# Embedding that ends group by group, and norms whose moments run a group ahead

## The edit

The embedding does its first three chunks for all groups, and then, for each group in turn, the last three. In both norms the moments of a group stand ahead of the scaling of an earlier one on VectorE, with two buffers for mean, variance and reciprocal root. The transposes of the first norm are interleaved with the rope inputs in a new order. In the attention loop, the scaling of the second norm moves to two groups later, behind `softmax_back`; its transpose moves behind `probs_T`, and ScalarE's copies follow.

```diff
--- before.py
+++ after.py
@@ -18,6 +18,7 @@
 S = SIDE * SIDE + 1
 T = B * S
 KC_TOK = CIN * PATCH * PATCH // 128
+KC_OPEN = 3
 DC = D // 128
 H, DK = 16, 16
 QR = 32
@@ -180,9 +181,9 @@
         oT = part(2 * 2 * ROWS).rearrange("p (g a r) -> p g a r", g=2, a=2)
         xn = sb("xn", [128, 2, D])
         stats = sb("stats", [128, 6])
-        mv = sb("mv", [128, 2])
-        rs = sb("rs", [128, 1])
-        veps, nhalf = sb("veps", [128, 1]), sb("nhalf", [128, 1])
+        mv = sb("mv", [128, 2, 2])
+        rs = sb("rs", [128, 2, 1])
+        veps, nhalf = sb("veps", [128, 2, 1]), sb("nhalf", [128, 1])
 
         red = sb("red", [128, 3, H])
         top = sb("top", [128, 2, FH, TOPK])
@@ -321,9 +322,9 @@
 
                 r = GROUPS[gi][1] * S
                 pool.wait_ge(var_ready, i + 1)
-                nc.gpsimd.tensor_scalar(veps[0:r, :], mv[0:r, 1:2], EPS, None, ALU.add).then_inc(pool_chain, 1)
+                nc.gpsimd.tensor_scalar(veps[0:r, i % 2, :], mv[0:r, i % 2, 1:2], EPS, None, ALU.add).then_inc(pool_chain, 1)
                 pool.wait_ge(pool_chain, i + 2)
-                nc.gpsimd.tensor_tensor(rs[0:r, :], veps[0:r, :], nhalf[0:r, :], ALU.pow).then_inc(rstd_ready, 1)
+                nc.gpsimd.tensor_tensor(rs[0:r, i % 2, :], veps[0:r, i % 2, :], nhalf[0:r, :], ALU.pow).then_inc(rstd_ready, 1)
 
             for gi in range(NG):
                 rstd(gi, gi)
@@ -439,11 +440,12 @@
                                ps[:, 6, 0:256].rearrange("p (a r) -> p a r", a=2)[:, :, 0:r]).then_inc(oT_ready, 1)
                 if gi >= NG - 2:
                     gated_copy(2 * (gi - NG + 2) + 1)
-                if gi >= 1:
-                    hn_copy(gi - 1)
+                if gi >= 2:
+                    hn_copy(gi - 2)
                 if gi + 2 < NG:
                     exponentials(gi + 2)
 
+            hn_copy(NG - 2)
             hn_copy(NG - 1)
 
             act.wait_ge(s_zero, 2)
@@ -485,32 +487,39 @@
 
                 dve.wait_ge(*newest[0])
 
-            norms = [0]
-
-            def norm(rows, src, dst, then):
-
-                norms[0] += 1
+            def moments(i, rows, src):
+
                 behind()
                 chain(nc.vector.bn_stats(stats[0:rows, :], src))
                 behind()
-                chain(nc.vector.bn_aggr(mv[0:rows, :], stats[0:rows, :]), var_ready)
-                dve.wait_ge(rstd_ready, norms[0])
-                behind()
-                chain(nc.vector.tensor_scalar(dst, src, mv[0:rows, 0:1], rs[0:rows, :],
+                chain(nc.vector.bn_aggr(mv[0:rows, i % 2, :], stats[0:rows, :]), var_ready)
+
+            def scaled(i, rows, src, dst, then):
+
+                dve.wait_ge(rstd_ready, i + 1)
+                behind()
+                chain(nc.vector.tensor_scalar(dst, src, mv[0:rows, i % 2, 0:1], rs[0:rows, i % 2, :],
                                               ALU.subtract, ALU.mult), then)
-
 
             dve.wait_ge(ld_pos, 16 * 2)
             chain(nc.vector.tensor_tensor(posful[0:ROWS, :], posful[0:ROWS, :], addend[0:ROWS, :], ALU.add))
+
+            def token_norm(gi):
+
+                r = GROUPS[gi][1] * S
+                if gi >= 2:
+                    dve.wait_ge(pe_xn, gi - 1)
+                scaled(gi, r, h[0:r, gi, :], xn[0:r, gi % 2, :], xn_ready)
 
             for gi, (b0, n) in enumerate(GROUPS):
                 r = n * S
                 dve.wait_ge(pe_emb, gi + 1)
                 behind()
                 chain(nc.vector.tensor_tensor(h[0:r, gi, :], ps[0:r, gi, 0:D], posful[0:r, :], ALU.add))
-                if gi >= 2:
-                    dve.wait_ge(pe_xn, gi - 1)
-                norm(r, h[0:r, gi, :], xn[0:r, gi % 2, :], xn_ready)
+                moments(gi, r, h[0:r, gi, :])
+                if gi >= 1:
+                    token_norm(gi - 1)
+            token_norm(NG - 1)
 
             cosb = con[:, C_COS:C_COS + S].unsqueeze(1).unsqueeze(1).broadcast_to([128, 2, B // 2, S])
             sinb = con[:, C_SIN:C_SIN + S].unsqueeze(1).unsqueeze(1).broadcast_to([128, 2, B // 2, S])
@@ -587,9 +596,14 @@
                 dve.wait_ge(pe_wo, gi + 1)
                 behind()
                 chain(nc.vector.tensor_tensor(h[0:r, gi, :], ps[0:r, 7, 0:D], h[0:r, gi, :], ALU.add), h_ready)
+                moments(NG + gi, r, h[0:r, gi, :])
+
+            def hidden_norm(gi):
+
+                r = GROUPS[gi][1] * S
                 if gi >= 2:
                     dve.wait_ge(pe_hn, gi - 1)
-                norm(r, h[0:r, gi, :], xn[0:r, gi % 2, :], hn_ready)
+                scaled(NG + gi, r, h[0:r, gi, :], xn[0:r, gi % 2, :], hn_ready)
 
             def gated_rest(u):
 
@@ -608,14 +622,18 @@
             softmax_front(1)
             for gi in range(1, NG):
                 softmax_back(gi)
+                if gi >= 2:
+                    hidden_norm(gi - 2)
                 if gi + 1 < NG:
                     softmax_front(gi + 1)
                 else:
                     gated_rest(0)
                     gated_rest(1)
                 hidden(gi - 1)
+            hidden_norm(NG - 2)
             hidden(NG - 1)
             gated_rest(2)
+            hidden_norm(NG - 1)
             gated_rest(3)
             for groups in (range(NG - 1), range(NG - 1, NG)):
                 dve.wait_ge(hnT_ready, 2 * (groups.stop))
@@ -784,20 +802,32 @@
                               ident[0:r, 0:r])
                 last.then_inc(done, 1)
 
-            for k in range(KC_TOK):
-                pe.wait_ge(ld_x[k], 16)
-                pe.wait_ge(ld_wtok[k], 16)
-                for gi, (b0, n) in enumerate(GROUPS):
-                    r = n * S
-                    last = mm(ps[0:r, gi, 0:D], patchT[:, k, b0 * S:b0 * S + r], wtok[:, k, :],
-                              start=(k == 0), stop=(k == KC_TOK - 1))
-                    if k == KC_TOK - 1:
-                        last.then_inc(pe_emb, 1)
-            pe.wait_ge(ld_con, 16)
-            for gi in range(NG - 1):
+            def embed(gi, k):
+                b0, n = GROUPS[gi]
+                r = n * S
+                return mm(ps[0:r, gi, 0:D], patchT[:, k, b0 * S:b0 * S + r], wtok[:, k, :],
+                          start=(k == 0), stop=(k == KC_TOK - 1))
+
+            def tokens_T(gi):
                 if gi >= 2:
                     pe.wait_ge(xnT_ready, gi - 1)
                 rows_T(gi, xn_ready, 6 + gi % 2, pe_xn)
+
+            for k in range(KC_OPEN):
+                pe.wait_ge(ld_x[k], 16)
+                pe.wait_ge(ld_wtok[k], 16)
+                for gi in range(NG):
+                    embed(gi, k)
+            for k in range(KC_OPEN, KC_TOK):
+                pe.wait_ge(ld_x[k], 16)
+                pe.wait_ge(ld_wtok[k], 16)
+            for gi in range(NG):
+                for k in range(KC_OPEN, KC_TOK):
+                    last = embed(gi, k)
+                last.then_inc(pe_emb, 1)
+            pe.wait_ge(ld_con, 16)
+            for gi in range(3):
+                tokens_T(gi)
 
             def rope_input(t, a, odd):
                 base = (D, 0)[t]
@@ -807,15 +837,18 @@
                 return last
 
             pe.wait_ge(ld_qkv, 16)
+            pe.wait_ge(xnT_ready, 3)
             for odd in range(2):
                 rope_input(0, 0, odd)
-            pe.wait_ge(xnT_ready, NG - 2)
-            rows_T(NG - 1, xn_ready, 6 + (NG - 1) % 2, pe_xn)
+            tokens_T(3)
+            tokens_T(4)
+            pe.wait_ge(xn_ready, NG)
             rope_input(1, 0, 0)
+            tokens_T(5)
+            rope_input(1, 0, 1)
             pe.wait_ge(xnT_ready, NG)
             rope_input(0, 1, 0)
             rope_input(0, 1, 1).then_inc(pe_qk, 1)
-            rope_input(1, 0, 1)
             rope_input(1, 1, 0)
             rope_input(1, 1, 1).then_inc(pe_qk, 1)
 
@@ -870,8 +903,6 @@
                 pe.wait_ge(pT_ready, gi + 1)
                 if gi >= 1:
                     pe.wait_ge(oT_ready, gi)
-                if gi >= 2:
-                    pe.wait_ge(hnT_ready, 2 * (gi - 1))
                 for i in range(n):
                     for c in range(PAIRS):
                         p0 = 32 * (c % 4)
@@ -881,6 +912,10 @@
                                   pT[0:2 * S, gi % 2, c, i * S:(i + 1) * S], start=True, stop=True,
                                   tile_position=(0, p0))
                 last.then_inc(pe_o, 1)
+
+            def hidden_T(gi):
+                pe.wait_ge(hnT_ready, 2 * gi)
+                rows_T(gi, hn_ready, 6, pe_hn, 256)
 
             def project(gi):
                 r = GROUPS[gi][1] * S
@@ -919,14 +954,14 @@
 
             for gi in range(NG):
                 probs_T(gi)
+                if gi >= 2:
+                    hidden_T(gi - 2)
                 if gi + 2 < NG:
                     scores(gi + 2)
                 attend(gi)
                 project(gi)
-                if gi >= 1:
-                    rows_T(gi - 1, hn_ready, 6, pe_hn, 256)
```

(4 more changed lines are left out.)

## What the kernel has to compute

```python
h = tokens(x, W, b, class_token, pos_emb)             # patch matmul of depth 768, plus position
h = h + attention(layernorm(h), w_qkv, w_o)           # 16 heads of 16, rope on q and k, causal
h = h + ffn(layernorm(h), ...)                        # top-8 product-key experts plus a gated MLP

def layernorm(x):
    m, v = mean(x, -1), var(x, -1)
    return (x - m) / sqrt(v + 1e-5)
```

## Baseline

| what | before |
| --- | --- |
| median of 3 runs | 287.52 us (286.29 to 287.82) |
| the profiled execution | 288.25 us, its span 286.5 us |
| TensorE matmul busy | 251.3 us (88%) |
| VectorE busy | 180.9 us (63%) |
| ScalarE busy | 57.3 us (20%) |
| GpSimd busy | 47.3 us (17%) |
| mean granted TensorE clock | 0.946 of full speed |
| chain that ended last | TensorE 50%, VectorE 38%, issue 4%, GpSimd 3% |

### Profiler output for the unedited kernel

One profiled execution on the slowest core, in us unless ns is written; L12 is line 12 of the kernel. 1 busy time (PEld: TensorE's weight loads), 2 busy tenths in 40 slices (PEclk: granted clock), 3 DMA queues, 4 the chain that ended last, 5 costly groups with the idle time before them and its releaser, 6 DMA issues.

```text
span 286.5 us, 4830 instructions
## 1 busy us (share of the span) xinstructions
PE 251.3 (88%) x1956; PEld 206.0 (72%) x1956; DVE 180.9 (63%) x461; ACT 57.3 (20%) x104; POOL 47.3 (17%) x65
## 2 busy tenths in 40 slices
PE   3995199588866689999999989989989999999996
PEld 2563167367755348888988989978868888888764
DVE  0005518978677642999999999889995867522100
ACT  1100000834334314222412273400000000000000
POOL 4002312700211152222504252000000000000000
PEclk9998569999997569999999999999999999999999
DMA  7950000013000036206113460030000000000000
GB/s 259 383 191 0 0 2 0 1 46 105 24 26 21 22 93 201 74 1 201 58 37 94 135 196 21 0 87 0 2 0 18 2 18 2 0 18 2 18 0 11
DMA packets 14805, 16.99 MB, mean 59 GB/s; under 512 B 848, under 2 KB 12992, under 8 KB 14784
## 3 DMA queue, kind: packets, MB, share of 16 engines
q1 hardware_dynamic: 13776, 15.70, 16.9%
q10 hardware_dynamic: 1008, 1.00, 1.0%
HBM read 15.48 MB, written 1.21 MB: 58 GB/s over the span
## 4 chain that ended last, share of the span: by engine, by line
PE 50%; DVE 38%; issue 4%; POOL 3%; ACT 2%; DMA 1%; DVEq 0%
PE ps L1018 22%; PE ps L981 9%; PE ps L792 6%; PE ps L1040 5%; DVE topi L666 3%; DVE big L765 3%; PE ps L805 3%; DVE top L663 3%; PE ps L1015 2%; PE ps L937 2%; POOL rs L326 2%; DVE big L524 2%; DVE stats L494 2%; DVE red L566 2%; DVE big L580 2%
## 5 line engine op out<-in xcount | busy, mean ns | idle before, releaser
L1018 PE MATMUL ps<-ue,big 128*128 128x256 f32 (+1 forms) x320 | 72.3, 381 | 1.4 <-DVE big L765 1.4
L1018 PEld LDWEIGHTS ps<-ue,big 128*128 128x128 f32 (+1 forms) x320 | 57.3, 182 | 12.0 <-DVE big L765 1.8
L981 PE MATMUL ps<-hn_hi,de_hi 128*128 128x296 f32 x128 | 40.7, 318 | 2.0 <-ACT big L466 1.1
L765 DVE TENSOR_TENSOR big<-ps,big 128x1024 f32<-128x1024 f32 (+1 forms) x19 | 22.7, 1197 | 26.9 <-PE ps L1040 26.2
L981 PE MATMUL ps<-hn_lo,de_hi 128*128 128x296 f32 x128 | 38.4, 300 | 0.0
L981 PE MATMUL ps<-hn_hi,de_lo 128*128 128x296 f32 x128 | 38.2, 299 | 0.0
L466 ACT ACTIVATE big<-ps 128x592 f32<-128x592 f32 x32 | 21.1, 665 | 44.5 <-PE ps L981 44.4
L981 PEld LDWEIGHTS ps<-hn_hi,de_hi 128*128 128x128 f32 x128 | 24.1, 188 | 4.5 <-DVE actT L712 1.9
L981 PEld LDWEIGHTS ps<-hn_lo,de_hi 128*128 128x128 f32 x128 | 24.1, 188 | 1.2 <-issue 1.2
L981 PEld LDWEIGHTS ps<-hn_hi,de_lo 128*128 128x128 f32 x128 | 24.1, 189 | 0.0
L792 PE MATMUL ps<-big 128*111 128x256 f32 (+1 forms) x72 | 20.1, 431 | 4.5 <-DMA big<-in_w_tok 4.5
(11 more groups left out here) (113 smaller groups left out, 345.7 us busy)
## 6 DMA issues: line engine op xcount, KB each, us to landing
de<-in_down_t SPq DMA_DIRECT2D x16, 256.0 KB, 2.8
ue<-in_up_e SPq DMA_DIRECT2D x4, 1024.0 KB, 6.1
big<-in_patches SPq DMA_DIRECT2D x6, 296.0 KB, 5.2
big<-in_w_tok ACTq DMA_DIRECT2D x6, 128.0 KB, 5.4
big<-in_w_qkv SPq DMA_DIRECT2D x1, 768.0 KB, 8.7
h_scratch<-big SPq DMA_DIRECT2D x5, 111.0 KB
late<-in_keys_bd SPq DMA_DIRECT2D x1, 512.0 KB, 9.8
downT<-in_wdown_t SPq DMA_DIRECT2D x1, 512.0 KB, 9.2
```

The lines of the kernel that those rows point to most:

```text
L765: chain(nc.vector.tensor_tensor(dst, pv, dst, ALU.mult), g_ready)
L981: last = mm(ps[:, 2 + 2 * (e % 2) + a, 0:HALF], half[:, (e // 2) % SPLITS, k, own], src[:, k, a * HALF:(a + 1) * HALF], start=(n == 0), st ...
L1018: last = mm(acc, sil[:, e, j * 128:j * 128 + Q * v], ue[:, e, :], start=False, stop=(e == EX - 1))
```

## Timing with the edit

Faster: a run takes 4.2% less time than it did.

The changed kernel takes 275.28 us (median of 4 runs, 274.63 to 276.26) against 287.62 us (4 runs) before: ratio 0.958, 95% interval 0.954 to 0.962. The profiled execution took 276.26 us, its span 274.5 us; TensorE's mean granted clock is 0.969 (0.946 before).

A forecast was written before the change was run, and what follows sets the result against it. Where the change acts, a serial chain of one group at a time was taken to bound the kernel, not any engine's work. 287.5 - 8.7 (first norm) - 3.5 (attention), half a microsecond given back, made 276.0 us, range 271.5 to 281.5.

The forecast's parts named there:

- The first saving: First norm and rope inputs: the keys' input ends near 35 instead of 43.9 us, 8.5 to 9 us saved.
- The forecast reason: First norm: two scalings run under the embedding matmuls; the third waits for the first transpose, behind all those matmuls.
- The embedding's end: Embedding matmuls: the last three chunks take about 1.45 us per group, group 5 still ending at 24.6 us.
- TensorE would keep its full clock: First norm and rope inputs: TensorE waits little and keeps full clock; at half clock the gain would be 3 us.
- Attention: Attention loop: VectorE's wait for the root disappears, 0.9 us from each of four 6.34 us periods, 3.5 us.
- TensorE would co-limit: Attention loop: with VectorE's wait gone, TensorE also limits the period, idling only about 1 us in it.
- The tail: Behind the attention loop: it keeps group 4's wait and gains a few tenths of a microsecond at most.
- half a microsecond given back in all: Whole kernel: half a microsecond of the summed savings is given back in reaching 276 us.
- What follows: Retrieval and experts, behind attention: they only shift in time.

## Looking back

### Why the prediction was right

The main cause: in the first norm, group after group had passed through VectorE, GpSimd and VectorE again with nothing beside it. With groups ending early and moments a group ahead, most of that runs under the embedding matmuls. From the end of those matmuls to the first rotation it was 19.35 us and is 10.01 us; with this half of the change alone (embedding, first norm and rope inputs) it was 10.00 us, and the kernel took 278.27 us, 9.2 of the 12.3 us.

- **The first saving, forecast as 8.5 to 9 us behind an unchanged end of the embedding.** Right: 9.34 us. It needs both halves. Counted from the end of the embedding matmuls, rotation came after 15.6 us when each group was scaled right behind its own moments (281.59 us), after 15.0 us when the groups ended within the last chunk (280.53 us), and after 10.0 us with both. In the first two of these the rope inputs were also slower by some 1.6 and 2.0 us, at half clock. Without that, rotation would have come after about 14 and 13 us (estimates), against 17.25 us in the kernel before with its clock kept up: 3 and 4 us nearer, and both halves 7, so at full clock the two about add up. All three have the new order of transposes and rope inputs; what it is worth by itself no run shows. The forecast reason held: in the changed kernel the third scaling waits for the first transpose at 23.5 us, so only two scalings fit under the matmuls.
- **The embedding's end, taken as unchanged at 24.6 us.** It was 23.55. Of the 1.03 us, 0.61 belong to the new order: the last three chunks take 8.15 instead of 8.76 us, in all four kernels with the new order of these matmuls and all four with the old (within 0.01 us). The pauses of weight loading around the 37-row group (0.34 and 0.41 us) come once and not once a chunk, 1.5 us less; the loads themselves take 0.87 us more. The other 0.42 lie before the second chunk, whose start scatters between executions (8.60 and 10.04 us in two with the same code there).
- **TensorE would keep its full clock in the first norm and the rope inputs.** Right: granted 1.00 throughout, where it was 0.50 from 28 to 40 us. Keeping the clock up in the old kernel, with matmuls that nothing uses, brought rotation only 2.1 us nearer and the time to 286.62 us, so the clock is the smaller part.
- **Attention, forecast as 3.5 us: 0.9 from each of four periods, since TensorE would co-limit.** It was 4.18 us. VectorE had no wait left and set a period of 5.42 us; TensorE fitted in. Three periods saved 0.89 to 0.95 us, as forecast. The first saved 1.41, since no scaling stands in it any more, and that part is not saved but moved: a scaling more stands behind the loop. With the second norm and the attention loop changed alone the loop was as short, 21.16 us, and the kernel took 285.25 us.
- **The tail, forecast to gain a few tenths, with half a microsecond given back in all.** This step failed: 2.55 us were lost between the last `softmax_back` and the first retrieval matmul. Three pieces make it up:
  - About 0.83 us is the order itself: group 3's scaling now stands in the tail (0.52 us from its start to the next operation), and group 5's root takes 0.85 instead of 0.56 us. The two kernels with the new order whose clock stayed at 1.00 through `project` of groups 4 and 5 agree: from the last `softmax_back` to the last scaling it is 9.19 us with the second norm and the loop changed alone and 9.18 with unused matmuls in TensorE's waits, against 8.35 us in the kernel before.
  - Another 0.88 us goes with half clock. The clock fell while TensorE waited 2.28 us for ScalarE (75.5 to 77.8 us); then `project` took 2.05 us for group 4 and 1.92 for group 5, and VectorE waited 0.99 us for the latter. In the old order half clock cost less: the kernel before had it from 92 us on, and VectorE waited there for nothing of TensorE's; with the old loop behind the new first norm, where the clock fell in the same wait, VectorE waited 0.44 us for `project`, and the way to the first query matmul was 0.33 us longer than in the kernel before.
  - The last 0.84 us are the queries, 7.26 instead of 6.42 us, because the clock came back 5.5 us after they began instead of 3.8. This piece does not follow the order of the loop: with the old loop behind the new first norm the queries took 7.25 us, and with the new loop behind the old first norm 5.99, in one execution each. With unused matmuls in TensorE's waits `project` took 1.12 and the queries 4.55 us, and the kernel 273.95 us.

So 276 against 275.28 us was right by its mechanism, but its closeness owes something to luck, in misses that cancel: 1.0 us in the embedding's end, 0.6 in the first saving and 0.7 in the loop against 2.0 in the tail. What follows, 174.95 us, only shifted, as forecast.

### What to carry to other kernels

When a small chain over several engines repeats per group, look at where its first link can start and at what each engine does meanwhile: ending the groups one by one or letting the moments run ahead gave 4 us each, both together over 9. Ask of a shorter period whether work has gone or only moved: a scaling that left the loop's first period came back behind its last. Count the end of such a loop separately, because the engine that was filled by the next group's work has none there, waits, and can lose its clock just ahead of long matmuls; work that another engine used to hide may then set the end.

### What the runs showed of the hardware

**The clock falls at different places in the same order of work.** In the loop of the kernel before it fell near 85.1 us, recovered near 88.6 and fell again at 92; with the same loop started 11 us earlier (first norm changed alone) it fell near 79.6 and stayed at 0.50 until 96.6 us. In the new loop it fell near 77.5 us in the changed kernel, 21 us after `softmax_back` of group 1, but with the first norm put back only near 92.6 us, 28 us after it. The length of a wait did not decide it: ahead of `attend` of group 4 TensorE waited 2.28 us in both of these, and the clock fell in that wait in the first and stayed at 1.00 through it in the second. What decides it stays open. A saving ahead of a stretch can so change that stretch's time by a microsecond or so: from group 5's `softmax_back` to the first retrieval matmul the old order took 19.45 us, and 20.64 us when started 11 us earlier.

**GpSimd's root took longer beside a subtraction on VectorE.** GpSimd's root took 0.57 us in the loop. For group 5 it took 0.85 us in each of the five kernels with the new order of the tail, which puts VectorE's subtraction of two tensors beside it, and 0.56 us in each of the three with the old order, where the subtraction came after it. No run moves the subtraction alone. From the timeline of the changed kernel:

```profile
86.39 0.71 DVE L613 TENSOR_TENSOR up_lo<-slots,up_hi 128x512 fp32r<-128x512 f32 x1
86.67 0.85 POOL L327 TENSOR_TENSOR rs<-veps,nhalf 37x1 f32<-37x1 f32 x1
```

The Trainium skill ("SBUF — State Buffer", section "Who interferes with whom") states that a VectorE instruction with two SBUF inputs contends with a GpSimd instruction that reads SBUF. The rows agree in direction, by 0.29 us.
